# First expert choices routed in four groups of eight tiles, each group's rows sent as soon as they are known

## The diff under test

The first choices are worked out in four groups of eight tiles. `logits` is raised after each chunk, and DVE starts on a group when its two chunks are in; the logits of the groups lie in banks 2 and 7 in turn. ACT does four exponentials (two of them inside its loop over the chunks), PE four pairs of counting products, two of them between router products. DVE carries the totals of the groups before in `before`. POOL sends a group's eight tiles when `to_ready` has counted it. The second choices are worked out for all tiles at once as before, and their gates, and the first choices' gates, behind their rows.

```diff
+        LOGITS = (2, 7)
+                def count(i, b):
+                    pe.wait_ge(ch_ready, b + 1 if i == 0 else B + 1)
+                    ts = slice(b * TB, (b + 1) * TB) if i == 0 else slice(0, NT)
+                    cols = slice(ts.start * E, ts.stop * E)
+                    one = pickb[:, i, ts, :].rearrange("p t e -> p (t e)")
+                    nc.tensor.matmul(k.ps[:, 3 + i, cols], k.cstb[:, C_TRI:C_TRI + P], one, start=True, stop=True)
+                    nc.tensor.matmul(k.ps[:, 5 + i, cols], onesb[:], one, start=True, stop=True).then_inc(counts, 1)
...
                 for i in range(NCH):
                     if i + 1 < NCH:
                         turn(i + 1)
                     pe.wait_ge(moved, i + 1)
+                    if i >= 4 and i % 2 == 0:
+                        pe.wait_ge(ex_go, i // 2 - 1)
                     for t in range(4 * i, 4 * i + 4):
-                        ins = nc.tensor.matmul(k.ps[:, 2, t * E:(t + 1) * E], ...
-                ins.then_inc(logits, 1)
+                        ins = nc.tensor.matmul(k.ps[:, LOGITS[i // 2 % 2], t * E:(t + 1) * E], ...
+                    ins.then_inc(logits, 1)
+                    if i in (3, 6):
+                        count(0, i // 3 - 1)
+                count(0, 2)
+                count(0, 3)
+                count(1, 0)
...
+                def exps(b):
+                    act.wait_ge(ex_go, b + 1)
+                    nc.scalar.activation(ex[:, ts, :], lg[:, ts, :], ACT.Exp).then_inc(e_ready, 1)
...
+                    if i in (3, 7):
+                        exps(i // 4)
+                exps(2)
+                exps(3)
...
-                pool.wait_ge(to_ready, 1)
-                pool.wait_ge(dve_plain, NT // 2)
-                pool.wait_ge(act_plain, NT // 2)
-                send_copies(nc, k, r, 0)
-                pool.wait_ge(to_ready, 2)
+                for b in range(B):
+                    pool.wait_ge(to_ready, b + 1)
+                    pool.wait_ge(dve_plain, (b + 1) * TB // 2)
+                    pool.wait_ge(act_plain, (b + 1) * TB // 2)
+                    send_copies(nc, k, r, 0, range(b * TB, (b + 1) * TB))
+                pool.wait_ge(to_ready, B + 1)
                 pool.wait_ge(copied, B)
-                send_copies(nc, k, r, 1)
+                send_copies(nc, k, r, 1, range(NT))
...
+                def places(i, ts, turn, tot, inc, keep, carry):
+                    one, sel, at = part(c1, ts), taken[:, i, ts, :], part(slot, ts)
+                    dve.wait_ge(counts, turn)
...                                  # copy of totals, scan, difference, sum, as L1799 to L1805
+                    if carry:
+                        L_(vec.tensor_tensor(one, one, before[:].broadcast_to([P, n, E]), ALU.add))
...                                  # as L1810 to L1819
+                    vec.tensor_copy(r.to[:, i, ts], row[:, i, ts]).then_inc(to_ready, 1)
+
+                for b in range(B):
+                    ts = slice(b * TB, (b + 1) * TB)
+                    dve.wait_ge(logits, 2 * (b + 1))
+                    raw = k.ps[:, LOGITS[b % 2], b * TB * E:(b + 1) * TB * E].rearrange("p (t e) -> p t e", e=E)
+                    L_(vec.tensor_reduce(col1[:, ts], raw, AX.X, ALU.max))
+                    vec.tensor_tensor(part(lg, ts), raw, wide(col1, ts), ALU.subtract).then_inc(ex_go, 1)
+                    dve.wait_ge(e_ready, b + 1)
+                    L_(vec.tensor_reduce(col1[:, ts], part(ex, ts), AX.X, ALU.add))
+                    L_(vec.reciprocal(col1[:, ts], col1[:, ts]))
+                    L_(vec.tensor_tensor(part(ex, ts), part(ex, ts), wide(col1, ts), ALU.mult))
+                    first_of(part(ex, ts), 0, ts)
+                    places(0, ts, b + 1, totb[:], incb[:], keepb[:], b > 0)
+                    ends = incb[:, :, TB - 1:TB].rearrange("p e a -> p a e")
+                    if b:
+                        L_(vec.tensor_tensor(before[:], before[:], ends, ALU.add))
+                    else:
+                        L_(vec.tensor_copy(before[:], ends))
+                dve.wait_ge(ex_go, B)
+                L_(vec.scalar_tensor_tensor(flat(l2), line(pick[:, 0, :, :]), NEG, flat(lg), ALU.mult, ALU.add))
+                first_of(l2[:], 1, every)
+                places(1, every, B + 1, tot[:], inc[:], keep1[:], True)
                 for i in range(2):
...
+                    L_(vec.tensor_tensor(slot[:], ex[:], taken[:, i, :, :], ALU.mult))
                     L_(vec.tensor_reduce(r.g[:, i, :], slot[:], AX.X, ALU.add))
```

More of the change, by code:

```diff
@@ L1665, in route @@
         pickb = sb("pickb", [P, 2, NT, E], BF16)
-        tot = sb("tot", [P, 2, E, NT])
-        inc = sb("inc", [P, 2, E, NT])
-        keep1 = sb("keep1", [P, E, NT])
+        taken = sb("taken", [P, 2, NT, E])
+        tot, inc, keep1 = (sb(n, [P, E, NT]) for n in ("tot", "inc", "keep1"))
+        totb, incb, keepb = (sb(n, [P, E, TB]) for n in ("totb", "incb", "keepb"))
+        before = sb("before", [P, 1, E])
+        LOGITS = (2, 7)
         col1, col2 = (sb(n, [P, NT]) for n in ("col1", "col2"))
@@ L1710, in _ @@
                     pe.wait_ge(moved, i + 1)
+                    if i >= 4 and i % 2 == 0:
+                        pe.wait_ge(ex_go, i // 2 - 1)
                     for t in range(4 * i, 4 * i + 4):
-                        ins = nc.tensor.matmul(k.ps[:, 2, t * E:(t + 1) * E], k.hT[:, t * P:(t + 1) * P], wr[:], start=True, stop=True)
-                ins.then_inc(logits, 1)
[L1714 to L1719, removed]
+                        ins = nc.tensor.matmul(k.ps[:, LOGITS[i // 2 % 2], t * E:(t + 1) * E], k.hT[:, t * P:(t + 1) * P], wr[:],
+                                               start=True, stop=True)
+                    ins.then_inc(logits, 1)
[4 more added lines that the diff above has]
+                count(1, 0)
             @block.scalar
             def _(act):
+                def exps(b):
+                    ts = slice(b * TB, (b + 1) * TB)
+                    act.wait_ge(ex_go, b + 1)
+                    nc.scalar.activation(ex[:, ts, :], lg[:, ts, :], ACT.Exp).then_inc(e_ready, 1)
                 act.wait_ge(var_ready, 1)
@@ L1734, in _ @@
                                              bias=r.ln2[:, 1:2], scale=r.ln2[:, 0:1]).then_inc(moved, 1)
-                act.wait_ge(ex_go, 1)
-                nc.scalar.activation(ex[:], lg[:], ACT.Exp).then_inc(e_ready, 1)
+                    if i in (3, 7):
+                        exps(i // 4)
+                exps(2)
+                exps(3)
                 act.wait_ge(dve_plain, NT // 2)
@@ L1769, in _ @@
                 L_(vec.memset(keep1[:, :, 0:1], 0.0))
+                L_(vec.memset(keepb[:], 1.0))
+                L_(vec.memset(keepb[:, :, 0:1], 0.0))
                 dve.wait_ge(loaded, 48)
[L1771 to L1787, removed]
@@ L1789, in _ @@
-                first_of(ex[:], 0)
-                vec.tensor_copy(pickb[:, 0, :, :], pick[:, 0, :, :]).then_inc(ch_ready, 1)
-                for i in range(2):
[L1792 to L1821, removed]
@@ new lines, in part, with wide, line, first_of @@
+                def part(t, ts):
+                    return t[:, ts, :]
+                def wide(t, ts):
+                    return t[:, ts].unsqueeze(2).broadcast_to([P, ts.stop - ts.start, E])
+                def line(t):
+                    return t.rearrange("p t e -> p (t e)")
+                def first_of(values, i, ts):
+                    top, one = col1[:, ts], part(c1, ts)
+                    order = k.cst[:, C_FIRST:C_FIRST + E].unsqueeze(1).broadcast_to([P, ts.stop - ts.start, E])
+                    L_(vec.tensor_reduce(top, values, AX.X, ALU.max))
+                    L_(vec.tensor_tensor(one, values, wide(col1, ts), ALU.is_equal))
+                    L_(vec.tensor_tensor(one, one, order, ALU.mult))
+                    L_(vec.tensor_reduce(top, one, AX.X, ALU.max))
+                    L_(vec.tensor_tensor(pick[:, i, ts, :], one, wide(col1, ts), ALU.is_equal))
+                    vec.tensor_copy(pickb[:, i, ts, :], pick[:, i, ts, :]).then_inc(ch_ready, 1)
@@ new lines, in places @@
+                def places(i, ts, turn, tot, inc, keep, carry):
+                    n = ts.stop - ts.start
+                    one, sel, at = part(c1, ts), taken[:, i, ts, :], part(slot, ts)
+                    dve.wait_ge(counts, turn)
+                    L_(vec.tensor_copy(tot, k.ps[:, 5 + i, ts.start * E:ts.stop * E].rearrange("p (t e) -> p e t", e=E)))
+                    L_(vec.tensor_tensor_scan(inc.rearrange("p e t -> p (e t)"), keep.rearrange("p e t -> p (e t)"),
+                                              tot.rearrange("p e t -> p (e t)"), 0.0, ALU.mult, ALU.add))
+                    L_(vec.tensor_tensor(one, inc.rearrange("p e t -> p t e"), tot.rearrange("p e t -> p t e"), ALU.subtract))
```

(21 more changed lines are left out.)

## The computation

```python
xt = layer_norm(hidden, ln2_w, ln2_b).reshape(T, D)
logits = xt @ router_w                                   # 4096 x 16
probs = softmax(logits)
m1 = one_hot(argmax(probs), E)
m2 = one_hot(argmax(where(m1 > 0, -inf, logits)), E)
loc1 = cumsum(m1, axis=0) - 1.0                          # place among the rows of its expert
loc2 = cumsum(m2, axis=0) - 1.0 + m1.sum(axis=0)         # second choices come behind all first ones
C = 2 * ceil(T / E)                                      # 512
m1 = m1 * (loc1 < C);  m2 = m2 * (loc2 < C)
g1 = (probs * m1).sum(-1);  g2 = (probs * m2).sum(-1)    # gates, then divided by their sum
xin = einsum('tec,td->ecd', dispatch, xt)                # rows gathered by expert and place
h = gelu(einsum('ecd,edf->ecf', xin, fc1_w) + fc1_b)
eout = (einsum('ecf,efd->ecd', h, fc2_w) + fc2_b) * 0.8
out = resid + einsum('tec,ecd->td', combine, eout)
```

## Where the time went without the edit

| | before |
|---|---|
| median of three executions | 2013.92 us |
| profiled execution, its span | 2011.04 us, 2009.3 us |
| PE, DVE, ACT, POOL busy | 83%, 76%, 59%, 42% of the span |
| sends of L1840 | 64, the first at 1754.25 us, the last at 1837.69 us |
| PE's granted clock, mean | 0.921 |

### Profiler output for the unedited kernel

One profiled execution on the slowest core, in us unless ns is written; L12 is line 12 of the kernel. 1 busy time (PEld: TensorE's weight loads), 2 busy tenths in 40 slices (PEclk: granted clock), 3 DMA queues, 4 the chain that ended last, 5 costly groups with the idle time before them and its releaser, 6 DMA issues. The chain is left out here.

```text
span 2009.3 us, 42118 instructions
## 1 busy us (share of the span) xinstructions
PE 1664.4 (83%) x15604; PEld 800.9 (40%) x15604; DVE 1533.7 (76%) x2718; ACT 1175.9 (59%) x2162; POOL 845.1 (42%) x1064
## 2 busy tenths in 40 slices
PE   4799999997899999999999937699999998402991
PEld 2566666664233333333232324233333334401771
DVE  5768788886899999999999877688888896540224
ACT  2322222225498989898998844478777776301332
POOL 1100100004488887877887736121222221074454
PEclk8889999998899999999999978799999999555996
DMA  2187000003210100111012104111111121112445
GB/s 82 64 133 100 0 0 0 0 0 93 86 22 21 38 21 22 33 26 21 22 38 70 33 7 146 45 24 40 39 40 40 38 68 53 47 49 59 139 128 147
DMA packets 95449, 102.18 MB, mean 51 GB/s; under 512 B 28112, under 2 KB 62496, under 8 KB 94768
## 3 DMA queue, kind: packets, MB, share of 16 engines
q1 hardware_dynamic: 91184, 91.45, 19.1%
q0 software_dynamic: 4096, 8.43, 1.2%
HBM read 63.09 MB, written 36.47 MB: 50 GB/s over the span
## 5 line engine op out<-in xcount | busy, mean ns | idle before, releaser
L1336 DVE TENSOR_REDUCE ba_at_top<-ps 128x2 f32<-128x1024 f32 x512 | 588.5, 1215 | 20.5 <-PE ps L1200 18.8
L1451 ACT ACTIVATE ba_at_ring<-ps 128x512 f32<-128x512 f32 x1024 | 556.8, 597 | 70.0 <-PE ps L1226 56.6
L1497 POOL TENSOR_TENSOR ba_at_ring<-ba_at_ring,rb_near 128x256 f32<-128x256 f32 (+2 forms) x640 | 485.5, 788 | 150.1 <-ACT ba_at_ring L1451 144.2
L1336 DVE TENSOR_REDUCE ca_at_top<-ps 128x2 f32<-128x1024 f32 (+3 forms) x384 | 348.1, 953 | 66.9 <-PE ps L1200 33.5
L1451 ACT ACTIVATE ca_at_ring<-ps 128x512 f32<-128x512 f32 (+1 forms) x640 | 318.8, 553 | 105.0 <-PE ps L1226 102.9
L1226 PE MATMUL ps<-qop,kop 49*128 49x512 bf16 (+3 forms) x1792 | 320.5, 366 | 32.4 <-DMA qop<-ca_at_negm 7.9
L1200 PE MATMUL ps<-kop,qop 48*128 48x512 bf16 (+3 forms) x1792 | 312.4, 364 | 30.5 <-DVE ca_at_top L1336 11.6
L1245 PE MATMUL ps<-ba_at_ring,ba_at_low 128*32 128x256 f32 (+1 forms) x4864 | 328.8, 356 | 10.5 <-ACT ba_at_osb L1438 9.1
L1487 POOL TENSOR_SCALAR_AFFINE_SELECT ca_at_ring<-ca_at_ring 128x512 f32<-128x512 f32 x128 | 80.8, 644 | 357.1 <-ACT ca_at_ring L1451 357.1
L520 ACT ACTIVATE gm_sg<-ps,gm_bias 128x512 f32<-128x512 f32 x128 | 88.0, 687 | 235.1 <-PE ps L460 235.1
L1226 PEld LDWEIGHTS ps<-qop,kop 49*128 49x128 bf16 x1792 | 81.4, 93 | 346.6 <-ACT ba_at_ring L1451 186.0
(11 more groups left out here) (323 smaller groups left out, 1729.2 us busy)
## 6 DMA issues: line engine op xcount, KB each, us to landing
cs_fc<-in_fc_w SPq DMA_DIRECT2D x32, 256.0 KB
qk_parts<-ba_at_ring SPq DMA_DIRECT2D x24, 256.0 KB, 3.8
qop<-qk_parts SPq DMA_DIRECT2D x64, 96.0 KB
kop<-qk_parts SPq DMA_DIRECT2D x64, 96.0 KB
qk_parts<-ca_at_ring SPq DMA_DIRECT2D x24, 256.0 KB, 3.7
ex_xi<-expert_rows_in SPq DMA_DIRECT2D x16, 258.0 KB, 3.3
expert_rows_in<-gm_zero SPq DMA_DIRECT2D x1, 4096.0 KB
expert_rows_out<-gm_zero SPq DMA_DIRECT2D x1, 4096.0 KB
```

Of the source, the lines that this page charges most:

```text
L1336: nc.vector.tensor_reduce(top[:, k0 // CH, half, :, pair, i % HB], k.ps[:, slot:slot + 2, 0:k1 - k0], AX.X, ALU.max).then_inc(a_read, 1)
L1451: nc.scalar.activation(ring[:, ring_of(u, n) * HG + t % HG, 0:width(n)], k.ps[:, B_BANK + bank_of(u, t), 0:width(n)], ACT.Exp).then_inc(ex ...
L1497: ins = nc.gpsimd.tensor_tensor(w, w, a.near[:, u % NG * HG + j, lo - (i - 1) * P:hi - (i - 1) * P], ALU.mult)
```

## On the chip

The edit saved 1.3% of the run time.

The changed kernel takes 1987.57 us (median of four executions, 1986.71 to 1990.24) beside 2014.99 for the kernel before: a ratio of 0.9868, 95% interval 0.9855 to 0.9882. Forecast were 1992.2 us in a range of 1987.5 to 2002. The profiled execution took 1987.81 us with a span of 1985.9.

What follows compares the result with a forecast made beforehand. `route` was taken to end at POOL's first send plus 64 steps, losses and landing. First send 22.3 us earlier, less 0.6 more loss, gives 21.7 us less: 2013.92 to 1992.2 us, range 1987.5 to 2002.

Steps and rivals of the forecast that it cites:

- Group 0: In `route`, the first eight tiles: rows at 1731.0 us, POOL's first send at 1731.95, 22.3 us earlier.
- Prices: DVE's chained instructions: 0.284 us on 128 elements, scan 0.42, difference 0.39, exponential 0.35; period of a group 8.8 us.
- ACT and PE: In `route`'s chunk loop: the moved table load and PE's waits cost nothing, with 0.4 us of cover.
- POOL doesn't run dry: POOL's sends never starve: second choices' rows at 1772.8 us, first 32 sends ended at about 1775.
- Losses: Sends beginning within two-SBUF-input DVE instructions wait for the rest, less 0.15 to 0.2 us: 4.5 in sum, previously 3.9.
- The landing: Behind the last send: 5.53 us until the read of the first expert's rows, carried over unchanged.
- The base: The stage's gain of 21.7 us, taken from the median of the runs shown, 2013.92 us.
- no loss at all: Case for POOL's sends losing nothing to DVE: 26.2 us less, from 2013.92.
- DVE doesn't set the pace: Denies the rival that DVE's group period is 11.9 us, longer than POOL's 10.1: 12 us less, 2001.9; chance 0.10.
- Short instructions don't shut POOL out: Denies the rival that they do so as often as long ones: loss 7.5 us, 18.7 less, 1995.2; chance 0.12.
- The groups are early: Denies the rival that PE's first count follows all router products: rows at 1740.1, 13 us less, 2001; chance 0.04.
- DVE isn't slower beside a send: Denies the rival that DVE waits for POOL's sends: stage end 15.7 us later, 2030 us; chance 0.04.

Runs made afterwards that it cites:

- `best`: Changed kernel with group 0's count before chunk 3's products, POOL waiting for rows last, updates waiting for the 56th send: 1990.15 us, 0.9872 of the kernel before.
- `two_groups`: Changed kernel with two groups of 16 tiles instead of four of eight: 2000.66 us, 0.9930 of the kernel before.
- `held`: Changed kernel with POOL waiting for the rows of all four groups before its first send: 2017.29 us, 1.0013 of the kernel before.

## Review

### Why the prediction was right

- *The bound.* Right. The end of the stage is the first send plus 64 steps; every experiment that moved the first send moved the read with it, but for the losses (and, in two kernels, the drain).
- *Group 0.* Start forecast at 1721.9, was 1721.91; one-hots 1725.7, were 1725.63; counts 1727.1, were 1726.92; rows 1731.0, were 1730.86; first send 1731.95, was 1731.81. The wait for chunk 3's products (1.30 us idle) is there. The step from 1753.30 to 1754.25 repeats as 0.95 and doesn't depend on the order of the waits (0.98 in `best`).
- *Prices.* 0.284 for a 128-element instruction became 0.29, scan 0.42 and difference 0.39 to 0.40 as taken; the period 8.6 instead of 8.8, the exponential 0.31 instead of 0.35.
- *ACT and PE.* Right, with the cover that was named; `two_groups` shows the price of losing it, 2.0 us.
- *POOL doesn't run dry.* Right: the second choices' rows at 1771.7 (forecast 1772.8), 1.6 us before the 32nd send ended, and the 33rd follows it with no gap.
- *Losses.* The mechanism was right and is now shown, the term was mis-sized: 4.5 forecast, 3.1 measured. Of it 0.24 belongs to the first send in every kernel (1.20 instead of 0.96), 0.3 fell beside groups 1 to 3 (0.6 taken), and the second choices and updates took 2.6 and not 3.9, because the phase was a kinder one: the scan of 1763.37 was met 0.54 us in and cost 0.49, where it had cost 0.95. `held` lost 3.8 with the same instructions.
- *The landing.* Wrong in name, harmless in the sum. I carried 5.53 us over as the landing of the last send. It is 4.1 us of drain and 1.4 of landing and barrier, which the change didn't touch (5.53 us in both).
- *The base.* 21.7 was forecast for the stage, 23.3 came: 1.4 from the losses and 0.1 from the first send. The medians' 27.4 hold 4.1 more, of which some 2.7 stay over all executions, open as above.
- *The median.* That it lies in the range is partly luck: 1987.57 us is 0.07 above the lower end and outside the forecast's own 1989 to 1996. From 1992.2 one comes to it by 1.6 us less in the stage, which has a cause, 4.1 less that no profile shows, and 1.1 more because the kernel before came out slower than the median I started from (2014.99, not 2013.92). The range reached so low for a case that didn't come, no loss at all. The support for the mechanism is the stage, 23.3 us against 21.7, and not the median.
- *The rivals.* DVE doesn't set the pace (8.6 against 10.1). Short instructions don't shut POOL out as long ones do: 20 sends lost 0.3 us. The groups are early. DVE isn't slower beside a send (0.29 before and beside).

### What to carry to other kernels

Where one engine has to issue a long row of equal steps, the time of the whole is its first step's time: give it a small first piece whose successors are still made faster than it eats them (8.6 us against 10.1 here; groups smaller than eight tiles weren't tried), and check the instruction that stands in order ahead of the first piece, as ACT's table load and PE's products did. An idle time that is called a landing should be held against a single transfer that something waits for; here 4.1 of 5.5 us was the end of a block.

### What I had not expected of the hardware

What waits for an indirect send runs 1.4 to 1.5 us after the end of its issue, while ending a block with GpSimd's queue drained costs 4.1 us more. Whether a DVE instruction slows the sends beside it hangs on phase and length more than on load: ten additions of 2.29 us cost 10.5 us, twenty of 1.22 us nothing. POOL's first send starts 0.95 to 0.98 us behind the rows it waits for and lasts 1.20 us in every kernel, whatever the order of its waits.
